# Graph attention by kind instead of by graph, a reordered software pipeline, a lag of 6 groups, and no loop

## The chip, the cores and the metric
One core of a Trainium2 chip. The metric is the time on the device in microseconds (us) of one execution of the whole program. It has five engines that run side by side and are held together by semaphores: PE (matmul), DVE (vector), ACT (scalar), POOL (here it mostly issues indirect DMAs) and SP (issues plain DMAs).

## What is computed
x is 128 graphs of 128 nodes with 128 features, float32; adj holds 0 or 1. All matrix products on features are float32.

```python
def gnn(h, adj, a0, a1, a2, a3, bias):        # h = layernorm(x)
    e_k = leaky(einsum('bid,bjd->bij', h * a_k[:, 0], h))   # k = 0..3, leaky: x or 0.2 x
    alpha = where(adj == k + 1, e_k, -big)                  # one kind for each entry
    return einsum('bij,bjd->bid', sigmoid(alpha), h) + bias
def ffn(x, gate_w, gate_b, w1, w2, w3):       # x = layernorm(x), 16 experts, hidden size 256
    probs = softmax(x @ gate_w + gate_b); take the two best, scale them to a sum of 1
    return sum over the two of p_e * ((silu(x @ w1[e]) * (x @ w2[e])) @ w3[e])
x = x + gnn(layernorm(x), ...)
x = x + ffn(layernorm(x), ...)
```

## The kernel before, in words
Work comes in 32 groups of 4 graphs (GB = 4, 512 tokens). Each token goes to two experts, so there are 32768 rows for 16 experts, packed into 271 tiles of 128 rows (TILES; 8 tiles a group, TPG, and 15 more for unfilled ends).

**Graph stage.** ACT writes the normalised rows hN (H1A, H1B, line 661). PE transposes them into bank bT (T1, line 479). ACT evacuates bT five times: four times scaled by a_k into sc (L625) and once plain into hT (L645); steps EVA, EVB, EVC. PE multiplies hT of each graph with that graph's sc of all four kinds at once, 512 columns (E01 and E23, two graphs each, L492), into the two banks of bE. DVE makes four masks, adj == k + 1 (MASK, L1009), and copies from bE into sel under each mask, 256 elements at a time (CP01, CP23, L860); sel was filled with -1e30 by POOL ahead of that (L441, part of step T1). Then the leaky step (L867), tanh on ACT (TANH), the product with hN into bT (OUT, L500 and L503), and x1 on DVE (X1, L977).

**Routing.** DVE takes the statistics of x1 (NY) and works out the norm in a chain of 13 short steps (NB); ACT writes the rows of h2 into hx (H2A and H2B, L630) and copies them for the second choice (HX, L657). PE transposes (T2, L511), ACT evacuates (H2T), PE makes the logits (LOG, L519), DVE finds the two best (LG, RA), PE the prefix sums (PREF), DVE the slots in the experts' lists (SLOT). POOL then sends 8 indirect DMAs of 128 rows a group to the expert's place in HBM: D0 to D3, two each, first choices in D0 and D1 (L449). LIST, LROW and LISTB append to the list of tiles.

**Expert stage.** SP loads a tile (L382), PE transposes it (L574), multiplies with w1 and w2 (L586), ACT makes silu (L701), DVE the product (hid, L1019), PE transposes that (L578, together with a later tile's L574, one ACT copy xh for both, L697) and multiplies with w3 (L597), ACT scales by the gate (yo, L705), and POOL stores the rows by an indirect DMA (L464). A tile passes the stages over five slots; yo has 8 buffers, xg 16. When all tiles are through, DVE adds the two rows of each token to x1, and ACT stores; the first 20 groups are summed between the last tiles, from tile 232 on, if the list allows.

**Order.** One list, ORDER, sets the program order of every engine: each engine walks it and issues its own part of each step. One walk of ORDER is one group's turn: eight slots ("F", 0) to ("F", 7), one tile each, with the graph and routing steps between. The number of a step is how many groups it lies back: ("H2A", 2) works on the group that came in two turns ago. Turn u runs the tiles from 8 (u - LAG). MIX lets DVE's open chains take steps in turn, as many rounds as its number says. FIRST_ORDER is the same without tiles, with WARM matmuls, for the first turns. Two turns (b = 0 and 1) make one period s; periods 5 to 13 are a hardware loop (LOOP) with waits against registers, the others are written out. At the end POOL sends 16 pad dispatches (PADS, L456), and SP waits for them before it loads tile 232.

Waits that matter here: H2A of a group waits until all 8 dispatches of the group two before have landed, as they read the same buffer hx (line 650):

```python
if step == "H2A":
    act.wait_ge(s_ln, (u + 3) * NORM + NORM)
    wait(act, s_disp[b], s * (2 * GB * 16))
```

and a store waits for its yo: `wait(pool, s_yo, tile(s, o) + 1)` (line 462).

Of the kernel before, what the change touches and what calls it, by code (L numbers as in the profile page):

```python
# [22 lines left out]
LAG = 7  # L23
# [23 lines left out]
def build(nc, x, adj, a0, a1, a2, a3, bias, gate_w, gate_b, w12d, w3d, out):  # L47
# [3 lines left out]
    with ExitStack() as ctx:  # L51
# [23 lines left out]
        sc = sb("sc", [P, GB, KINDS, P])  # L75
        mask = sb("mask", [P, KINDS, GB * P], U16)
# [81 lines left out]
        s_clr = sem("sel_cleared")  # L158
# [21 lines left out]
        s_disp = [sem(f"dispatched{b}") for b in range(2)]  # L180
# [30 lines left out]
        def bc(ap, shape):  # L211
# [26 lines left out]
        FIRST_ORDER = [("WARM", 16), ("LIST", 4), ("T1", 0), ("EVA", 0), ("RA", 3), ("NB", 1), ("MIX", 5), ("D3", 4),  # L238
                       ("WARM", 12), ("EVB", 0), ("MIX", 5), ("WARM", 12), ("EVC", 0), ("MIX", ALL), ("GT", 3),
                       ("WARM", 20), ("MASK", 0), ("E01", 0), ("H2A", 2), ("H2B", 2), ("LROW", 4), ("PREF", 3), ("SLOT", 3),  # L240
                       ("LISTB", 4), ("CP01", 0), ("MIX", ALL), ("PADS", 4), ("HX", 2), ("T2", 2), ("H2T", 2), ("D0", 3),
                       ("WARM", 12), ("OUT", 1), ("E23", 0), ("ADJ", -1), ("NX", -2), ("MIX", ALL), ("D1", 3), ("H1A", -1),
                       ("WARM", 12), ("X1", 1), ("CP23", 0), ("MIX", 3), ("H1B", -1), ("LOG", 2), ("D2", 3), ("WARM", 12),
                       ("MIX", ALL), ("LG", 2), ("NY", 1), ("TANH", 0), ("LOAD", 0)]
        NORMS = ("NB",)
        LAST_S = (TILES - 1 + DEPTH + TPG * LAG) // (2 * TPG)

        def walk(fn, s, first, last):

            for b in range(2):  # L250
                for step, back in (FIRST_ORDER if last < (LAG - 1) // 2 else ORDER):
# [10 lines left out]
                    if hi >= 0 and lo < (GROUPS + 1 if step in NORMS else GROUPS):  # L262
                        fn(step, s + at // 2 if at // 2 else s, at % 2, None)

        LOOP = (5, GROUPS // 2 - 2)

        def program(eng, fn):
            for s in range(LOOP[0]):
                walk(fn, s, s, s)
# [24 lines left out]
        scv = sc[:, :, :, :].rearrange("p g k i -> p (g k i)")  # L294
# [6 lines left out]
        def _(sp):  # L301
# [14 lines left out]
            def early_load(q):  # L316

                if q == FIRST_SUM:

                    sp.wait_ge(s_e, G)  # L320
# [36 lines left out]
            def body(step, s, b, c):  # L357
# [12 lines left out]
                if step == "F" and has(s, c):  # L370
                    if (c + TPG * LAG) % TPG == 0:

                        if not (isinstance(s, int) and u - 4 > GROUPS):
                            wait(sp, s_list, u - 4)
                            apart(sp)
                            wait(sp, s_disp[1 - b], (s - 2 + b) * (2 * GB * 16))
                        if isinstance(s, int) and u == GROUPS + 4:
# [28 lines left out]
        def _(pool):  # L406
# [28 lines left out]
            def body(step, s, b, c):  # L435
                u = s * 2 + b
                if step == "T1":

                    wait(pool, s_lk, u)
                    apart(pool)  # L440
                    nc.gpsimd.memset(sel[:, :], NEG).then_inc(s_clr, 1)  # L441
                if step in ("D0", "D1", "D2", "D3"):
# [5 lines left out]
                    for n in range(2 * int(step[1]), 2 * int(step[1]) + 2):  # L448
                        nc.gpsimd.indirect_dma_start(  # L449
                            out=xs[:, :], out_offset=bass.IndirectOffsetOnAxis(ap=slot[b][:, n:n + 1], axis=0),  # L450
                            in_=hx[b][:, n * ROW:(n + 1) * ROW], in_offset=None).then_inc(s_disp[b], 16)
# [21 lines left out]
        def _(pe):  # L473
# [3 lines left out]
            def body(step, s, b, c):  # L477
                u = s * 2 + b
                if step == "T1":

                    wait(pe, s_h, u + 1)
                    wait(pe, s_x1, u - 1)
# [3 lines left out]
                if step in ("E01", "E23"):  # L486

                    wait(pe, s_sc, u + 1)
                    pair = 0 if step == "E01" else 1
                    wait(pe, s_sel, (u * 2 + pair) * KINDS)  # L490
                    for g in (2 * pair, 2 * pair + 1):
                        nc.tensor.matmul(bE[:, g % 2, :], hT[:, g * P:(g + 1) * P], sc[:, g, :, :].rearrange("p k i -> p (k i)"),  # L492
                                         start=True, stop=True).then_inc(s_e, 1)
                if step == "OUT":
# [4 lines left out]
                    wait(pe, s_h2T, u)  # L499
                    nc.tensor.matmul(bT[:, :], ones[:, :], bias3[:, :], start=True, stop=False, skip_group_check=True)  # L500
                    wait(pe, s_al, u + 1)
                    for g in range(GB):
                        last = nc.tensor.matmul(bT[:, g * D:(g + 1) * D], al[:, g * P:(g + 1) * P], hN[b][:, g * D:(g + 1) * D],  # L503
                                                start=False, stop=True, skip_group_check=True)
                    last.then_inc(s_go, 1)
                if step == "T2":

                    wait(pe, s_h2, u + 1)
                    wait(pe, s_sc, (u + 3) if not (isinstance(s, int) and u + 2 >= GROUPS) else GROUPS)
                    for g in range(GB):  # L510
                        last = nc.tensor.transpose(bT[:, g * P:(g + 1) * P], hxv[b][:, 0, g, 0:D], ident[:, :])  # L511
                    last.then_inc(s_t2, 1)
                if step == "LOG":
# [3 lines left out]
                    wait(pe, s_list, u - 1)  # L517
# [15 lines left out]
                if step == "PREF":  # L533

                    wait(pe, s_rt, u * RT + 5)
                    n = GB * E
# [20 lines left out]
            def slot_f(s, b, c):  # L557
# [7 lines left out]
                if has(s, x_) or has(s, t_):  # L565
                    if (c + TPG * LAG) % TPG == 0 and not (isinstance(s, int) and u - 4 > GROUPS):

                        wait(pe, s_list, u - 4)
# [36 lines left out]
        def _(act):  # L605
# [18 lines left out]
            def scaled(k):  # L624
                nc.scalar.activation(sc[:, :, k, :], bT[:, :].rearrange("p (g i) -> p g i", g=GB), ACT.Copy,  # L625
                                     scale=acol[:, k:k + 1])
# [6 lines left out]
            def body(step, s, b, c):  # L633
                u = s * 2 + b
                if step == "EVA":

                    wait(act, s_th, u + 1)
                    wait(act, s_e, u * GB)
# [4 lines left out]
                if step == "EVC":  # L643
                    scaled(3)
                    nc.scalar.activation(hT[:, :], bT[:, :], ACT.Copy).then_inc(s_sc, 1)  # L645
# [38 lines left out]
                if step == "H2T":  # L684
                    wait(act, s_t2, u + 1)
                    wait(act, s_lg, u)
                    nc.scalar.activation(h2T[:, :], bT[:, :], ACT.Copy).then_inc(s_h2T, 1)
# [43 lines left out]
        def _(dve):  # L731
            v = nc.vector
            def parts(s, b):

                u = s * 2 + b
                x1_too = not (isinstance(s, int) and u < 1)
# [357 lines left out]
```

## Time and profile before
| | |
|---|---|
| median of 3 runs | 877.02 us (873.13 to 877.85) |
| profiled execution, its own time | 877.35 us |
| its span, first to last instruction | 875.6 us |
| granted TensorE clock, mean | 0.947 |
| busy: PE, weight loads, DVE, ACT, POOL | 737.6, 498.9, 583.0, 580.8, 562.9 us |
| HBM | 58 MB read, 45 MB written |

Busy means that the engine executes; issuing a DMA, a wait or a register instruction is not counted. Ends of matmuls are modelled, so busy PE is a little more than its work. In a group's row stand busy time and mean ns of one, and behind the last bar the idle time before them with what ended it.

### The profile page before, as it was taken

To read this page: it belongs to the slowest core of one execution; us is meant where nothing else is said; L and a number is where in the kernel's file an instruction comes from. 1 tells how busy PE (TensorE), PEld (TensorE's weight loads), DVE (VectorE), ACT (ScalarE), POOL (GpSimd) and SP (SyncE) were. 2 spreads that over 40 slices of the span, in tenths; PEclk is the share of its full clock that TensorE was granted. 3 is DMA by queue.
4 is the path that set the end of the run, shared out by engine and by line. 5 is a ranking of instruction groups with operands and counts; after the bars stand their busy time and mean duration, and the time that the engine had idled before them with its cause. 6 is when DMAs were issued, how large, how long until landed. Compare 5 with 4: busy or idle time off the path is not lost.

```text
span 875.6 us, 23015 instructions
## 1 busy us (share of the span) xinstructions
PE 737.6 (84%) x4455; PEld 498.9 (57%) x4456; DVE 583.0 (67%) x2980; ACT 580.8 (66%) x1426; POOL 562.9 (64%) x596
## 2 busy tenths in 40 slices
PE   5788679999998999999999999999998795099940
PEld 4566446666665666666666666666665573066620
DVE  5676867777776777777777777777776442045636
ACT  3554567777777777777777777777776564056730
POOL 2015536777767777777777777777777777746640
PEclk9998889999999999999999999999999999589975
DMA  8512123333333333333333333332222222189958
GB/s 303 171 53 65 53 76 93 99 98 99 97 94 97 97 97 97 97 97 98 98 97 97 97 97 97 97 98 86 75 74 81 77 77 70 52 257 314 313 182 342
DMA packets 78257, 104.08 MB, mean 119 GB/s; under 512 B 16000, under 2 KB 52864, under 8 KB 77936
## 3 DMA queue, kind: packets, MB, share of 16 engines
q1 hardware_dynamic: 56208, 59.06, 24.0%
q0 software_dynamic: 17376, 35.90, 11.4%
q10 hardware_dynamic: 4608, 8.39, 2.5%
q8 instruction: 24, 0.39, 0.2%
q14 instruction: 41, 0.34, 0.1%
HBM read 57.97 MB, written 45.32 MB: 118 GB/s over the span
## 4 chain that ended last, share of the span: by engine, by line
PE 32%; issue 20%; POOL 16%; DMA 11%; ACT 8%; DVE 3%; SPq 2%; ACTq 1%; POOLq 1%; DVEq 0%
PE bH L586 11%; POOL dispatched L449 9%; DMA dispatched<-hx,slot 7%; PE bO L597 6%; POOL expert_rows L464 6%; PE bE L492 5%; ACT hx L630 3%; PE bXH L578 3%; PE bT L503 2%; POOL dispatched L456 2%; PE bXH L574 2%; PE bT L511 2%; DMA al_h2T<-expert_rows 1%; ACT sc L625 1%; PE bR L519 1%
## 5 line engine op out<-in xcount | busy, mean ns | idle before, releaser
L464 POOL DMA_INDIRECT expert_rows<-yo,xg x271 | 268.7, 992 | 125.4 <-issue 76.0
L449 POOL DMA_INDIRECT dispatched<-hx,slot x256 | 256.2, 1001 | 104.4 <-issue 82.2
L586 PE MATMUL bH<-w,xh 128*128 x542 | 282.3, 603 | 0.5 <-DVE hid L1019 0.3
L597 PEld LDWEIGHTS bO<-w3s,xh 128*128 128x128 f32 x1084 | 161.0, 192 | 142.1 <-issue 139.2
L1019 DVE TENSOR_TENSOR hid<-sl,bH 128x256 f32<-128x256 f32 x271 | 113.6, 419 | 132.1 <-ACT sl L701 121.5
L697 ACT ACTIVATE xh<-bXH 128x384 f32<-128x384 f32 (+1 forms) x274 | 134.3, 490 | 71.2 <-PE bXH L578 58.5
L597 PE MATMUL bO<-w3s,xh 128*128 x1084 | 168.5, 278 | 3.6 <-issue 1.8
L860 DVE COPY_PREDICATED sel_lk<-mask,bE 128x256 f32<-128x256 uint16 x256 | 113.1, 442 | 59.4 <-PE bE L492 40.0
L492 PE MATMUL bE<-sc,hT 128*128 128x512 f32 x256 | 127.6, 622 | 17.3 <-ACT hT L645 14.1
L701 ACT ACTIVATE sl<-bH 128x256 f32<-128x256 f32 x271 | 105.7, 390 | 43.4 <-PE bH L586 40.3
L574 PE MATMUL bXH<-ident,xg 128*128 128x128 f32 x271 | 79.2, 292 | 44.2 <-DMA xg<-dispatched 31.9
L705 ACT ACTIVATE yo<-bO,xg 128x128 f32<-128x128 f32 x271 | 101.9, 376 | 15.6 <-PE bO L597 7.2
L578 PE MATMUL bXH<-ident,hid 128*128 128x128 f32 x542 | 104.5, 275 | 0.0
L630 ACT ACTIVATE hx<-xall,nmr,rs 128x128 f32 (+1 forms) x128 | 52.7, 483 | 71.5 <-DMA dispatched<-hx,slot 69.6
L625 ACT ACTIVATE sc<-bT,acol 128x512 f32<-128x512 f32 x128 | 83.8, 694 | 1.8 <-PE bT L484 1.3
L586 PEld LDWEIGHTS bH<-w,xh 128*128 128x128 f32 x542 | 82.8, 193 | 3.5 <-issue 3.3
L574 PEld LDWEIGHTS bXH<-ident,xg 128*128 128x128 f32 x271 | 40.9, 151 | 60.4 <-issue 38.6
L492 PEld LDWEIGHTS bE<-sc,hT 128*128 128x128 f32 x256 | 45.1, 196 | 52.4 <-issue 36.1
L578 PEld LDWEIGHTS bXH<-ident,hid 128*128 128x128 f32 x542 | 68.9, 143 | 7.2 <-issue 7.2
L630 ACT ACTIVATE hN<-xall,nmr,rs 128x128 f32 (+1 forms) x128 | 55.0, 483 | 17.4 <-PE bT L503 14.6
L750 DVE BATCH_NORM_STATS2 st<-xall 128x6 f32 (+1 forms) x256 | 55.4, 279 | 6.8 <-DMA xall<-in_x 5.4
L511 PE MATMUL bT<-ident,hx 128*128 128x128 f32 x128 | 21.7, 294 | 31.0 <-ACT hx L630 31.0
(110 smaller groups left out, 921.3 us busy)
## 6 DMA issues: line engine op xcount, KB each, us to landing
xg<-dispatched SPq DMA_DIRECT2D x271, 65.0 KB, 1.9
xall<-in_x SPq DMA_DIRECT2D x32, 256.0 KB
adji<-in_adj_t SPq DMA_DIRECT2D x32, 256.0 KB
sc<-expert_rows SPq DMA_DIRECT2D x16, 512.0 KB
out_x<-xall ACTq DMA_DIRECT2D x32, 256.0 KB
expert_rows<-yo,xg POOLq DMA_INDIRECT x271, 2.2
w<-in_w SPq DMA_DIRECT2D x1, 4096.0 KB, 14.9
dispatched<-hx,slot POOLq DMA_INDIRECT x256
```

Source lines behind the costliest of these rows:

```text
L449: nc.gpsimd.indirect_dma_start(out=xs[:, :], out_offset=bass.IndirectOffsetOnAxis(ap=slot[b][:, n:n + 1], axis=0), in_=hx[b][:, n * ROW:(n ...
L464: nc.gpsimd.indirect_dma_start(out=y[:, :], out_offset=bass.IndirectOffsetOnAxis(ap=xg[o % RING][:, D:D + 1].bitcast(U32), axis=0), in_=yo ...
L492: nc.tensor.matmul(bE[:, g % 2, :], hT[:, g * P:(g + 1) * P], sc[:, g, :, :].rearrange("p k i -> p (k i)"), start=True, stop=True).then_in ...
L574: last = nc.tensor.transpose(bXH[:, 0:P], xg[x_ % RING][:, 0:D], ident[:, :])
L578: last = nc.tensor.transpose(bXH[:, (1 + h) * P:(2 + h) * P], hid[t_ % 2][:, h * P:(h + 1) * P], ident[:, :])
L586: nc.tensor.matmul(bH[h_ % 2][:, :], xh[h_ % 2][:, 0:P], w12[:, bass.ds(e * (2 * HID), 2 * HID)], start=True, stop=True).then_inc(s_hp, 1)
L597: last = nc.tensor.matmul(bO[:, 0:D], xh[(c - 1) % 2][:, (1 + h) * P:(2 + h) * P], w3s[:, bass.ds(e * (2 * D) + h * D, D)], start=(h == 0) ...
L630: return nc.scalar.activation(into, xall[:, bass.ds(u * (GB * D) + g * D, D)], ACT.Identity, bias=nmr[:, n:n + 1], scale=rs[:, n:n + 1])
L697: nc.scalar.activation(xh[c % 2][:, lo:hi], bXH[:, lo:hi], ACT.Copy).then_inc(s_xh, 1)
L701: nc.scalar.activation(sl[h_ % 2][:, :], bH[h_ % 2][:, 0:HID], ACT.Silu).then_inc(s_sl, 1)
L860: v.copy_predicated(into, mask[:, k, pair * 2 * P:(pair + 1) * 2 * P].rearrange("p (g i) -> p g i", g=2), bE[:, :, k * P:(k + 1) * P]).the ...
L1019: v.tensor_tensor(hid[h_ % 2][:, :], sl[h_ % 2][:, :], bH[h_ % 2][:, HID:2 * HID], ALU.mult).then_inc(s_hid, 1)
```

## The change
The order of steps is new, the lag is 6, the loop is gone. E is computed by kind (E0 to E3): for one kind, four matmuls of 128 columns, one a graph, into one of bE's banks, and DVE selects by kind over all four graphs. The first kind is an add of bE and a penalty pen (0 or -1e30), so POOL's memset goes. OUT and T2 write to bE in place of bT. The dispatch semaphore is split into first choices (s_d0) and second choices (s_d1): H2A waits for the first, HX for the second. The distances of the other waits follow.

```diff
-LAG = 7
+LAG = 6
-        ORDER = [("F", 0), ("T1", 0), ("EVA", 0), ("RA", 3), ("NB", 1), ("MIX", 5), ("LIST", 4), ("D3", 4),
-                 ("F", 1), ("EVB", 0), ("MIX", 5),
-                 ("F", 2), ("EVC", 0), ("MIX", ALL), ("GT", 3),
-                 ("F", 3), ("MASK", 0), ("E01", 0), ("H2A", 2), ("H2B", 2), ("LROW", 4), ("PREF", 3),
-                 ("F", 4), ("SLOT", 3), ("LISTB", 4), ("CP01", 0), ("MIX", ALL), ("PADS", 4), ("HX", 2), ("T2", 2),
-                 ("H2T", 2), ("D0", 3),
-                 ("F", 5), ("OUT", 1), ("E23", 0), ("ADJ", -1), ("NX", -2), ("MIX", ALL), ("D1", 3), ("H1A", -1),
-                 ("F", 6), ("X1", 1), ("CP23", 0), ("MIX", 3), ("H1B", -1), ("LOG", 2), ("D2", 3),
-                 ("F", 7), ("MIX", ALL), ("LG", 2), ("NY", 1), ("TANH", 0), ("LOAD", 0)]
+        ORDER = [("F", 0), ("T1", 0), ("LISTB", 3), ("X1", 1), ("MIX", ALL), ("NY", 1), ("LOG", 2), ("EVA", 0), ("D2", 3),
+                 ("F", 1), ("LOAD", 0), ("E0", 0), ("EVB", 0), ("NB", 1), ("MIX", 8), ("D3", 3), ("PADS", 3),
+                 ("F", 2), ("E1", 0), ("EVC", 0), ("LG", 2), ("RA", 2), ("CP0", 0), ("MIX", ALL), ("HX", 2),
+                 ("F", 3), ("E2", 0), ("CP1", 0), ("MIX", ALL), ("H2A", 1),
+                 ("F", 4), ("E3", 0), ("PREF", 2), ("CP2", 0), ("MIX", ALL), ("GT", 2), ("H2B", 1), ("ADJ", -1),
+                 ("F", 5), ("CP3", 0), ("SLOT", 2), ("MIX", ALL), ("H1A", -1),
+                 ("F", 6), ("T2", 1), ("LIST", 2), ("MIX", ALL), ("MASK", -1), ("TANH", 0), ("D0", 2),
+                 ("F", 7), ("OUT", 0), ("LROW", 2), ("NX", -2), ("MIX", ALL), ("H2T", 1), ("H1B", -1), ("D1", 2)]
+        FIRST_ORDER = [step for step in ORDER if step[0] != "F"]
+        for at in range(len(FIRST_ORDER) - 1, -1, -1):
+            if FIRST_ORDER[at][0] in ("T1", "E0", "E1", "E2", "E3", "T2", "LROW"):
+                FIRST_ORDER.insert(at, ("WARM", 10))
...
-            with eng.Fori(LOOP[0], LOOP[1]) as s:
-                walk(fn, s, LOOP[0], LOOP[1] - 1)
-            for s in range(LOOP[1], LAST_S + 1):
+            for s in range(LAST_S + 1):
                 walk(fn, s, s, s)
...
-                if step == "T1":
-
-                    wait(pool, s_lk, u)
-                    apart(pool)
-                    nc.gpsimd.memset(sel[:, :], NEG).then_inc(s_clr, 1)
...
-                    for g in (2 * pair, 2 * pair + 1):
-                        nc.tensor.matmul(bE[:, g % 2, :], hT[:, g * P:(g + 1) * P], sc[:, g, :, :].rearrange("p k i -> p (k i)"),
-                                         start=True, stop=True).then_inc(s_e, 1)
+                    k = int(step[1])
+                    wait(pe, s_sc, u * KINDS + k + 1)
+                    if k == 0:
+                        wait(pe, s_x1, u)
+                    elif k == 1:
+                        wait(pe, s_h2T, u - 1)
+                    wait(pe, s_sel, u * KINDS + k - 1)
+                    for g in range(GB):
+                        last = nc.tensor.matmul(bE[:, k % 2, g * P:(g + 1) * P], hT[:, g * P:(g + 1) * P], sc[:, k, g * P:(g + 1) * P],
+                                                start=True, stop=True)
+                    last.then_inc(s_e, 1)
...
                     if step == "H2A":
-                        act.wait_ge(s_ln, (u + 3) * NORM + NORM)
-                        wait(act, s_disp[b], s * (2 * GB * 16))
+                        act.wait_ge(s_ln, (u + 2) * NORM + NORM)
+                        wait(act, s_d0[b], s * (GB * 16))
...
                 if step == "HX":
                     wait(act, s_h2, u + 1)
+                    wait(act, s_d1[b], s * (GB * 16))
...
-                    v.copy_predicated(into, mask[:, k, pair * 2 * P:(pair + 1) * 2 * P].rearrange("p (g i) -> p g i", g=2),
-                                      bE[:, :, k * P:(k + 1) * P]).then_inc(s_sel, 1)
+                if k == 0:
+                    wait(dve, s_lk, u)
+                    wait(dve, s_mask, u + 1)
+                    v.tensor_tensor(sel, bE[:, 0, :], pen[:, :], ALU.add).then_inc(s_sel, 1)
+                else:
+                    wait(dve, s_sel, u * KINDS + k)
+                    apart(dve)
+                    v.copy_predicated(sel, mask[:, k - 1, :], bE[:, k % 2, :]).then_inc(s_sel, 1)
...
                     wait(dve, s_adjb, u + 1)
-                    for k in range(KINDS):
-                        last = v.tensor_single_scalar(mask[:, k, :], adjb[:, :], float(k + 1), ALU.is_equal)
+                    wait(dve, s_sel, u * KINDS)
+                    v.tensor_scalar(pen[:, :], adjb[:, :], 1.0, NEG, ALU.not_equal, ALU.mult)
+                    for k in range(1, KINDS):
+                        last = v.tensor_single_scalar(mask[:, k - 1, :], adjb[:, :], float(k + 1), ALU.is_equal)
```

## Rows read from the trace of the kernel before

**Rows 1.** The page's 40 slices of the span, PE and POOL.
```profile
PE   5788679999998999999999999999998795099940
...
POOL 2015536777767777777777777777777777746640
```

**Rows 2.** Windows: busy us (count) of PE, PEld, DVE, ACT, POOL; clock, DMA share, GB/s.
```profile
10.60:122.50 111.90, 85.79 (x802) 63.78 (x800) 79.79 (x431) 58.22 (x118) 33.23 (x37) 0.91 0.34 115
86.18:101.61 15.43, 13.03 (x140) 9.94 (x137) 12.76 (x81) 9.20 (x19) 5.38 (x6) 1.00 0.18 57
275.42:493.34 217.92, 207.60 (x1170) 137.42 (x1170) 163.73 (x893) 171.57 (x432) 163.53 (x170) 1.00 0.33 97
580.47:667.55 87.08, 82.11 (x470) 54.62 (x468) 63.82 (x348) 65.94 (x169) 65.36 (x68) 1.00 0.26 78
645.82:742.78 96.96, 80.17 (x471) 55.97 (x469) 48.02 (x271) 57.94 (x150) 72.45 (x75) 0.96 0.24 74
767.97:875.60 107.63, 71.88 (x372) 48.08 (x372) 58.26 (x104) 50.57 (x125) 47.95 (x43) 0.83 0.85 284
```

**Rows 3.** Groups by line on POOL, ten turns, 275.42 to 493.34.
```profile
L449 POOL DMA_INDIRECT dispatched<-hx,slot x80 | 80.7, 1009 | 23.0 <-issue 19.0 <-ACT yo L705 4.0
L464 POOL DMA_INDIRECT expert_rows<-yo,xg x80 | 77.4, 968 | 31.4 <-issue 21.3 <-ACT hx L657 10.1
```

**Rows 4.** Timeline of POOL in a written-out turn, 627.5 to 637 us.
```profile
628.99 0.54 POOL L441 MEMSET sel_lk<- 128x512 f32 x1
629.70 1.03 POOL L449 DMA_INDIRECT dispatched<-hx,slot  x1 [0.17 <-issue]
...
636.75 0.97 POOL L464 DMA_INDIRECT expert_rows<-yo,xg  x1 [0.94 <-ACT hx L657]
```

**Rows 5.** Groups by line on ACT, the same ten turns: H2A and H2B.
```profile
L630 ACT ACTIVATE hx<-xall,nmr,rs 128x128 f32 x40 | 16.5, 482 | 21.0 <-DMA dispatched<-hx,slot 21.0
```

**Rows 6.** Lines L697, L456 (first and last start), and ACT's timeline at 767.97.
```profile
L697 ACT ACTIVATE xh<-bXH x274: 261/491/547, 122.5 to 840.2; 128x384 f32<-128x384 f32 x134, 128x128 f32<-128x128 f32 x2, 128x256 f32<-128x256 f32 x1
...
L456 POOL DMA_INDIRECT dispatched<-padx,pslot x16: 967/968/971, 742.8 to 761.9; - x16
...
767.97 0.49 ACT L697 ACTIVATE xh<-bXH 128x384 f32<-128x384 f32 x1 [31.18 <-PE bXH L578]
```

**Rows 7.** Timeline of PE in one turn, and the group of E's weight loads.
```profile
204.69 0.30 PE L574 MATMUL bXH<-ident,xg 128*128 128x128 f32 x1
...
206.36 0.27 PE L574 MATMUL bXH<-ident,xg 128*128 128x128 f32 x1
...
221.52 1.05 PE L503 MATMUL bT<-hN,al_h2T 128*128 128x128 f32 x8
222.41 1.88 PE L492 MATMUL bE<-sc,hT 128*128 128x512 f32 x4
224.13 0.27 PE L574 MATMUL bXH<-ident,xg 128*128 128x128 f32 x1
...
L492 PEld LDWEIGHTS bE<-sc,hT 128*128 128x128 f32 x256 | 45.1, 196 | 52.4 <-issue 36.1
```

**Rows 8.** Groups by line on DVE, the same ten turns: select, masks, leaky step.
```profile
L860 DVE COPY_PREDICATED sel_lk<-mask,bE 128x256 f32<-128x256 uint16 x80 | 35.4, 443 | 15.9 <-PE bE L492 10.0 <-DVE sel_lk L860 1.5 <-issue 1.3
...
L1009 DVE TENSOR_SCALAR mask<-adjb 128x512 uint16<-128x512 bf16 x40 | 10.2, 317 | 0.0
L867 DVE SCALAR_TENSOR_TENSOR sel_lk<-sel_lk 128x512 f32<-128x512 f32 x10 | 6.9, 692 | 0.3
```

**Rows 9.** DMA queues by kind, 230 to 570 (first two rows), then 580 to 668.
```profile
q1 hardware_dynamic: 21736, 16.09, 18.7%
q0 software_dynamic: 7976, 16.47, 13.4%
...
q8 instruction: 5, 0.08, 0.5%
q14 instruction: 10, 0.08, 0.4%
```

More of the change, by code:

```diff
@@ L179, in build @@
         s_list = sem("list_appended")
-        s_disp = [sem(f"dispatched{b}") for b in range(2)]
+        s_d0 = [sem(f"first_choices_dispatched{b}") for b in range(2)]
+        s_d1 = [sem(f"second_choices_dispatched{b}") for b in range(2)]
         s_padi = sem("pad_slots")
@@ L238, in build @@
[L238 to L244, printed above, removed]
@@ L250, in walk @@
             for b in range(2):
-                for step, back in (FIRST_ORDER if last < (LAG - 1) // 2 else ORDER):
+                for step, back in (FIRST_ORDER if last < LAG // 2 else ORDER):
                     if step == "F":
@@ L261, in walk @@
                     lo, hi = 2 * first + at, 2 * last + at
-                    if hi >= 0 and lo < (GROUPS + 1 if step in NORMS else GROUPS):
+                    if hi >= 0 and lo < GROUPS:
                         fn(step, s + at // 2 if at // 2 else s, at % 2, None)
-        LOOP = (5, GROUPS // 2 - 2)
         def program(eng, fn):
-            for s in range(LOOP[0]):
-                walk(fn, s, s, s)
-            with eng.Fori(LOOP[0], LOOP[1]) as s:
-                walk(fn, s, LOOP[0], LOOP[1] - 1)
-            for s in range(LOOP[1], LAST_S + 1):
+            for s in range(LAST_S + 1):
                 walk(fn, s, s, s)
@@ L371, in body @@
                     if (c + TPG * LAG) % TPG == 0:
-                        if not (isinstance(s, int) and u - 4 > GROUPS):
-                            wait(sp, s_list, u - 4)
+                        if not (isinstance(s, int) and u - 3 > GROUPS):
+                            wait(sp, s_list, u - 3)
                             apart(sp)
-                            wait(sp, s_disp[1 - b], (s - 2 + b) * (2 * GB * 16))
-                        if isinstance(s, int) and u == GROUPS + 4:
+                            wait(sp, s_d0[b], (s - 1) * (GB * 16))
+                            apart(sp)
+                            wait(sp, s_d1[b], (s - 1) * (GB * 16))
+                        if isinstance(s, int) and u == GROUPS + 3:
                             sp.wait_ge(s_pads, 16 * E)
@@ L481, in body @@
                     wait(pe, s_h, u + 1)
-                    wait(pe, s_x1, u - 1)
+                    wait(pe, s_sc, u * KINDS)
                     for g in range(GB):
@@ L498, in body @@
                         pe.wait_ge(s_bias, 8)
-                    wait(pe, s_h2T, u)
-                    nc.tensor.matmul(bT[:, :], ones[:, :], bias3[:, :], start=True, stop=False, skip_group_check=True)
+                    wait(pe, s_sel, u * KINDS + KINDS - 1)
+                    nc.tensor.matmul(bE[:, 0, :], ones[:, :], bias3[:, :], start=True, stop=False, skip_group_check=True)
                     wait(pe, s_al, u + 1)
                     for g in range(GB):
-                        last = nc.tensor.matmul(bT[:, g * D:(g + 1) * D], al[:, g * P:(g + 1) * P], hN[b][:, g * D:(g + 1) * D],
+                        last = nc.tensor.matmul(bE[:, 0, g * D:(g + 1) * D], al[:, g * P:(g + 1) * P], hN[b][:, g * D:(g + 1) * D],
                                                 start=False, stop=True, skip_group_check=True)
@@ L508, in body @@
                     wait(pe, s_h2, u + 1)
-                    wait(pe, s_sc, (u + 3) if not (isinstance(s, int) and u + 2 >= GROUPS) else GROUPS)
+                    wait(pe, s_sel, KINDS * (u + 2) if not (isinstance(s, int) and u + 2 > GROUPS) else KINDS * GROUPS)
                     for g in range(GB):
-                        last = nc.tensor.transpose(bT[:, g * P:(g + 1) * P], hxv[b][:, 0, g, 0:D], ident[:, :])
+                        last = nc.tensor.transpose(bE[:, 1, g * P:(g + 1) * P], hxv[b][:, 0, g, 0:D], ident[:, :])
                     last.then_inc(s_t2, 1)
@@ L516, in body @@
                     wait(pe, s_so, u * SO)
-                    wait(pe, s_list, u - 1)
+                    wait(pe, s_list, u)
                     for g in range(GB):
@@ L535, in body @@
                     wait(pe, s_rt, u * RT + 5)
+                    wait(pe, s_list, u)
                     n = GB * E
@@ L565, in slot_f @@
                 if has(s, x_) or has(s, t_):
-                    if (c + TPG * LAG) % TPG == 0 and not (isinstance(s, int) and u - 4 > GROUPS):
-                        wait(pe, s_list, u - 4)
+                    if (c + TPG * LAG) % TPG == 0 and not (isinstance(s, int) and u - 3 > GROUPS):
+                        wait(pe, s_list, u - 3)
                     wait(pe, s_xh, tile(s, c))
@@ L637, in body @@
                     wait(act, s_th, u + 1)
-                    wait(act, s_e, u * GB)
+                    wait(act, s_e, u * KINDS)
+                    nc.scalar.activation(hT[:, :], bT[:, :], ACT.Copy)
                     scaled(0)
@@ L735, in parts @@
                 u = s * 2 + b
-                x1_too = not (isinstance(s, int) and u < 1)
+                x1_too = not (isinstance(s, int) and u < 0)
                 x_too = not (isinstance(s, int) and u + 2 >= GROUPS)
@@ L990, in body @@
                                     bc(gbr[:, None, :], [P, GB, E]), ALU.add).then_inc(s_rt, 1)
-                if step == "CP01":
-                    chains.append(select(s, b, 0))
-                if step == "CP23":
-                    chains.append(select(s, b, 1))
+                if step in ("CP0", "CP1", "CP2", "CP3"):
+                    chains.append(select(s, b, int(step[2])))
                 if step == "LIST":
@@ L1054, in _ @@
             in_turn([norm_b(-1, 1), constants()])
+            body("MASK", 0, 0, None)
             program(dve, body)
```

52 lines of the change are left out of this document (20 added, 32 removed).

## The prediction, made before the run
> **What bounds the kernel now.** Read the page's slices first [rows 1]: PE stands at 9 tenths (once 8) and POOL at 7 (once 6) from the seventh slice to the thirtieth, then PE falls to nothing in the 35th while POOL stays at 7. So two engines are candidates in the middle, and near the end something makes PE wait although work is left. Then the windows [rows 2], which cut the span into stages. I call a turn one pass through ORDER for one b: one group of four graphs and eight F slots. Seven turns pass before the first tile (10.60 to 122.50, 111.9 us, 16.0 us each); the ten turns from 275.42 to 493.34 take 217.92 us, 21.8 us each; after the last group's first turn (667.55) only experts and leftovers remain, and from 767.97 to the end 107.6 us go to the last 39 tiles and the sums.
>
> In a middle turn PE is busy 20.8 us, DVE 16.4, ACT 17.2, POOL 16.4 [rows 2]. POOL's 16.4 is misleading: its 160 indirect DMAs in ten turns are busy 158.1 us, but ahead of nearly each stand 0.30 us of issue [rows 3, 4], so they follow each other at 1.27 us. Sixteen of them (8 dispatches, 8 expert stores) plus the memset fill 21.3 us of 21.8. What is left is one wait a turn [rows 4]: the store at 636.75 starts 0.64 us later than the usual 0.30. The circle behind it is seen on ACT [rows 5]: H2A waits 21.0 us in ten turns for the dispatch of its own buffer. H2A (slot 3) asks for all eight dispatches of two groups before, whose last two are issued in slot 0 of the same turn (D3); POOL is behind by then, ACT stands, the expert output of slot 4 comes late, and POOL starves. **POOL's queue, closed into a circle by H2A, sets the 21.8 us.** PE only fills the time.
>
> The hole at the end is POOL's too: the 16 pad dispatches start at 742.8 and the last at 761.9, and tile 232 may not be loaded before they have landed, so ACT waits 31.18 us until 767.97 [rows 6].
>
> **The change, part by part.**
>
> *1. Start.* LAG 6 puts the first tile after six turns. A turn without tiles that has all its graph work and no long wait takes 15.4 us (the window 86.18 to 101.61, DVE busy 12.8 of it) [rows 2]. The new order runs part of DVE's chains alone instead of interleaved, and has more links (E2 waits for CP0, E3 for CP1), but drops work and the wait of H2A for the fresh D3; fewer WARM matmuls (70 for 96 a turn) hide in PE's idle time. I keep 15.4: ACT's first scaling, where the first window begins, at 10.6 [rows 2] plus 6 x 15.4 is 103, in place of 122.5 [rows 6]. Bounds: 14.3 us a turn (DVE's busy 12.8 and 1.5 of waits) gives 96, 16.9 (a new link of 1.5 us exposed) gives 112.
>
> *2. The middle turn on POOL.* The memset leaves (0.54 and its 0.17 of issue, 0.7 us) [rows 4]. H2A now waits for the first choices only (D0 and D1, slots 6 and 7 of the turn before), four slots of slack for ACT where there were three and two dispatches fewer in between; HX has a whole turn. The wait of about 0.5 us a turn should go. POOL's floor is 80.7 + 77.4 + 160 x 0.30 us in ten turns, that is 20.6 us a turn [rows 3].
>
> *3. The middle turn on PE.* E by kind makes 16 matmuls of 128 columns of 4 of 512. OUT has the same form as the new ones: its 8 passes run from 221.52 to 222.41, 0.11 us a pass; two old matmuls (4 passes) run from 222.41 to 224.13, 0.43 a pass [rows 7]. So 32 x 0.11 = 3.6 us against 8 x 0.43 = 3.4: plus 0.1 to 0.2 us. PE's busy time of 20.8 a turn includes modelled tails; a bare tile slot is 1.67 us from start to start (204.69 to 206.36) [rows 7]. PE's own floor is therefore at most 20.9 us.
> The row that tells is the OUT row, where 8 weight loads were no obstacle. The Trainium skill (TensorE: Matmul & The Clock Gate, LDWEIGHTS) says that a weight load takes P / 1.2 ns, 107 ns for 128 columns, which would just match the 0.11 us pass; by an estimate from that page, were the loads added instead of overlapped, 24 more of them would cost 2.6 us a turn.
>
> *4. The middle turn on DVE and ACT.* Eight predicated copies of 256 at 0.44 us (3.5 us) become three of 512 and an add of 512. Not shown in the trace; the nearest rows bound them: no less than one copy of 256 (0.44), no more than two (0.89), and I take 0.69, as the 512-element operation on f32 at L867 measures [rows 8]. That is 2.8 us. The masks lose one of 0.32 us and gain a penalty of f32 output (0.32 to 0.69) [rows 8]. DVE ends near 16 us of the turn: cover of 4 us. But its work is bunched: LIST, MASK and NX stand in slots 6 and 7 behind CP3, SLOT and the leaky step of slot 5; hid of slot 7 may come up to 1 us late for PE's next transposes. ACT's work is unchanged.
> So POOL's floor is 20.6, PE's 20.9, DVE's bunching 0 to 1 more. I take **20.9 us a turn**, nearest to what two engines show; the ends are 20.6 and 21.8 (nothing gained).
>
> *5. No loop, constant waits.* Four written-out turns (580.47 to 667.55) take 87.08 us, 21.77 each, the looped ten 21.79 each [rows 2]. The written-out stretch fetches instructions (15 packets), the looped one has none in 340 us [rows 9], at the same pace: I cost it at nothing, hidden behind POOL's queue; without that cover 0.02 us a turn either way, by the difference of the rows.
> The Trainium skill (Runtime: NRT & Kernel Launch, Instruction fetch mechanics) says that sequential fetch is hidden and a taken branch to a page not held stalls; by that rule removing the back jumps could only help, and the sum without loop would be the same or a few us less.
>
> *6. From the last group's turn to the pads.* Before, turn 31 starts at 645.82 and the pads at 742.8: 97.0 us for 74 DMAs and one memset [rows 2]. Counted by ORDER: from slot 0 of turn 31 to the pads (turn 35, slot 4) POOL has 34 dispatches and 37 stores, and it was 3 behind. Now the pads stand in turn 34, slot 1, with 28 dispatches and 26 stores ahead, 3 behind again: 57 x 1.27 = 72.5 us. PE is busy less in that stretch than POOL is with its issue gaps (PE 80 of 97 us, POOL all of it), so POOL sets it.
>
> *7. Pads to end.* From the pads' start to ACT's copy of tile 232 was 25.2 us (742.8 to 767.97), and from there 107.6 us to the end, with the DMA engines at 0.85 [rows 2, 6]. Both stay: same tiles, same early sums. The six stores still open behind the pads (three before) hold SP's first y load about 1 us: +1.
>
> **The sum.** First tile 103; turns 6 to 30, 25 x 20.9 = 522.5, gives 625.5; pads at 698.0; tile 232 at 723.2; end at 830.8 + 1 = 832. Span before: 875.6, profiled execution 877.35, so 1.8 us lie around it; it is 0.3 us above the median of 877.02. Predicted: 832 + 1.8 = **834 us**, minus 43. Of these 19.5 come from the start, 0.8 from the middle (25 turns of 20.9 for 24 that took 523.3), 24.5 from the shorter queue to the pads (72.5 for 97.0), less the 1 us.
> The gain hangs on POOL: moving the tiles one turn earlier helps because dispatches and stores, which POOL does one after another, begin earlier and with fewer holes.
>
> **Rivals.**
> *A. The period does not shrink.* DVE's bunched slots 5 to 7 or ACT's new order take the place of H2A's wait and a turn stays at 21.8. For: PE idles only 1 us a turn now, so any 1 us wait shows. Against: DVE and ACT have 4 us each. Time: 834 + 25 x 0.9 = 857. Chance 0.18.
> *B. The start gives the turn back.* The new chain (E2 after CP0, E3 after CP1, lk, TANH, OUT, X1) is exposed while no tile fills PE, so six turns last as long as seven did: first tile at 122. For: every step of it is in one turn now, and PE's clock in this stage is 0.91 [rows 2], it could fall further with fewer WARM matmuls (it has two levels, 1.2 and 2.4 GHz). Against: DVE has LIST, MASK and NX to do between lk and X1. Time: 834 + 19 = 853. Chance 0.08.
> *C. Weight loads surface: slower.* The place is E0 to E3 on PE, 32 loads for 8. A load lasts 0.20 us by its row [rows 7]; if the 24 more stood alone, a turn would need 20.9 + 4.7 = 25.6 us: 834 + 25 x 4.7 = 952; at half of that, 893. It decides from 1.7 us a turn on (43 / 25). Against it the OUT row. Chance 0.05.
> *D. All floors met.* 20.6 a turn and 14.3 at the start: 834 - 7.5 - 7 = 820. Chance 0.14.
> *E. The change does not do what it says:* POOL is no bound once H2A is free and PE paces everything at its bare slots, so that POOL's relief is idle time; then the pads still wait for POOL's 57 DMAs. This gives 834 to 840 and is inside the forecast.
> The forecast itself, 20.7 to 21.3 a turn and a start of 98 to 108, has 0.55.
>
> **Range and chances.** A and B reach to 857, D to 820; both joined with the bounds give 812 to 860, which leaves out C, and A with B together. A measurement of this kernel can tell 0.5%, 4.4 us. Faster by more: all but C and some of the unforeseen, 0.93; within: 0.02; slower: 0.05.
>
> **What the profile after would show.** Right: no memset on POOL; 16 indirect DMAs a turn at 1.27 us with no idle released by ACT; the hx group on ACT with hardly any wait for the dispatch; the first xh copy near 103; pads from about 698; the stretch after tile 232 again 108 us. Wrong in step 3: PE passes of E over 0.11 us apart. Wrong in step 4: hid (DVE) released late by masks or list steps, PE's bXH transposes waiting for DVE. Wrong in step 1: turns over 16 us before the first tile, with PE or DVE waiting for the selects. Wrong in step 5: waits called issue on all engines at once, in turns that ran looped before. Wrong in step 7: the last stage longer than 110 us.

## The result and the profile after
The changed kernel takes 831.7 us in the median (831.0 to 837.4, 4 runs) against 875.4: a ratio of 0.9515, 95% interval 0.9463 to 0.9567. Measured a second time, on six runs beside other kernels, it was 0.9479 (0.9442 to 0.9516). The profiled execution took 831.6 us, its span 829.8.

The same stages as in [rows 2], by the windows of the changed kernel (columns as there). They are: before the first tile, turns 6 to 30, turn 31 to the pads, pads to tile 232, and the rest.

```profile
10.60:100.09 89.49, 72.00 (x770) 67.30 (x774) 71.02 (x371) 50.56 (x105) 26.44 (x26) 0.94 0.40 138
100.09:620.47 520.38, 505.66 (x3479) 398.35 (x3505) 414.73 (x2136) 439.15 (x1071) 395.27 (x393) 1.00 0.34 100
620.47:696.90 76.43, 66.41 (x397) 48.33 (x396) 36.89 (x193) 47.69 (x119) 58.07 (x60) 0.96 0.26 80
696.90:722.16 25.26, 0.91 (x4) 0.94 (x5) 0.00 (x0) 0.00 (x0) 19.32 (x20) 0.52 0.17 55
722.16:829.80 107.64, 70.37 (x372) 47.49 (x371) 58.17 (x104) 50.52 (x125) 50.60 (x45) 0.83 0.85 287
```

| | before | forecast | after |
|---|---|---|---|
| first tile (copy xh) | 122.5 | 103 | 100.1 |
| a middle turn | 21.8 | 20.9 | 520.38 / 25 = 20.8 |
| first pad | 742.8 | 698.0 | 696.9 |
| copy of tile 232 | 768.0 | 723.2 | 722.2 |
| from there to the end | 107.6 | 108.6 | 107.6 |

The circle through H2A is gone. The groups on ACT and POOL over ten turns (265.05 to 472.46) answer to [rows 5] and [rows 3]:

```profile
L622 ACT ACTIVATE hx<-xall,nmr,rs 128x128 f32<-128x128 f32 x40 | 17.4, 483 | 0.0
```
```profile
L451 POOL DMA_INDIRECT expert_rows<-yo,xg x78 | 81.5, 1045 | 23.8 <-issue 20.4 <-ACT yo L698 3.4
L436 POOL DMA_INDIRECT dispatched<-hx,slot x80 | 78.0, 974 | 24.4 <-issue 21.0 <-ACT yo L698 3.4
```

The wait for the dispatch ahead of H2A went from 21.0 us to nothing. On POOL the idle time is 0.30 us a DMA and no more, also where it is put down to yo: in these ten turns POOL never starves. But the stores' mean rose from 968 to 1045 ns. The timelines of POOL and DVE in turn 21 show which store pays:

```profile
426.26 0.97 POOL L451 DMA_INDIRECT expert_rows<-yo,xg  x1 [0.30 <-issue]
427.53 1.69 POOL L451 DMA_INDIRECT expert_rows<-yo,xg  x1 [0.30 <-issue]
```
```profile
428.08 0.41 DVE L999 TENSOR_SCALAR pen<-adjb 128x512 f32<-128x512 bf16 x1
428.42 0.68 DVE L1001 TENSOR_SCALAR mask<-adjb 128x512 uint16<-128x512 bf16 x3
```

The store that lies beside the penalty and the masks lasts 0.72 us longer. From 265 to 600 us 13 stores in 16 turns are lengthened so, by 0.4 to 0.9 us; six more DMAs are lengthened beside other work of DVE, most of them beside the leaky step (L858) and what follows it. And PE now meets POOL at another place, at the head of the next turn (timeline of PE):

```profile
414.20 1.06 PE L483 MATMUL bE<-sc,hT 128*128 128x128 f32 x8
415.09 0.27 PE L567 MATMUL bXH<-ident,xg 128*128 128x128 f32 x1
...
430.74 0.30 PE L567 MATMUL bXH<-ident,xg 128*128 128x128 f32 x1 [1.04 <-DMA xg<-dispatched]
```

SP may load a turn's first tile only when D3 of the group four back has landed. POOL issued that one at 424.99 and SP the load at 428.00, so PE stood 1.04 us. Over turns 6 to 30 PE stood 10.3 us so:

```profile
PE bXH L567 <- DMA xg<-dispatched: 10.3, 11, 3.1
```

The three numbers are us in total, times, and the longest. The first of the three rows above is a part of E by kind, and it ends where the second begins: 8 passes in 0.89 us, 0.11 a pass, as the OUT row had promised [rows 7].

### The profile page after: what moved, and what is told of

It is laid out like the page before. It is cut to its first block, busy times and chain, and to the rows that moved or that the text cites. A ratio compares the mean times of both kernels' runs of the same rounds, so it can differ in the third digit from the quotient of the medians.

```text
span 829.8 us, 21608 instructions
## 1 busy us (share of the span) xinstructions
PE 717.8 (87%) x5035; PEld 564.6 (68%) x5067; DVE 586.2 (71%) x2840; ACT 591.5 (71%) x1426; POOL 555.1 (67%) x564
## 4 chain that ended last, share of the span: by engine, by line
PE 45%; POOL 16%; issue 14%; DMA 10%; DVE 3%; ACT 2%; SPq 1%; POOLq 0%; DVEq 0%; ACTq 0%
PE bH L579 17%; PE bO L590 9%; POOL expert_rows L451 7%; PE bE L483 7%; POOL dispatched L436 7%; DMA dispatched<-hx,slot 4%; PE bXH L571 4%; DMA xg<-dispatched 3%; PE bXH L567 3%; DMA al_h2T<-expert_rows 2%; PE bR L511 2%; POOL dispatched L443 2%; PE bE L495 1%; PE bT L471 1%; ACT yo L698 1%
## 5 line engine op out<-in xcount | busy, mean ns | idle before, releaser
L451 POOL DMA_INDIRECT expert_rows<-yo,xg x271 | 282.2, 1042 | 100.5 <-issue 77.6
L436 POOL DMA_INDIRECT dispatched<-hx,slot x256 | 252.0, 984 | 137.5 <-issue 84.3
L590 PEld LDWEIGHTS bO<-w3s,xh 128*128 128x128 f32 x1084 | 163.6, 193 | 137.8 <-issue 136.4
L483 PE MATMUL bE<-sc,hT 128*128 128x128 f32 x1024 | 140.2, 281 | 1.3 <-ACT sc L618 1.0
L483 PEld LDWEIGHTS bE<-sc,hT 128*128 128x128 f32 x1024 | 127.9, 196 | 3.7 <-ACT sc L618 2.4
L698 ACT ACTIVATE yo<-bO,xg 128x128 f32<-128x128 f32 x271 | 99.6, 367 | 20.2 <-PE bO L590 8.4
L852 DVE COPY_PREDICATED sel_lk<-mask,bE 128x512 f32<-128x512 uint16 x96 | 70.2, 731 | 43.0 <-PE bE L483 42.4
L622 ACT ACTIVATE hx<-xall,nmr,rs 128x128 f32<-128x128 f32 x128 | 55.7, 484 | 20.5 <-DVE nmr L786 13.2
L743 DVE BATCH_NORM_STATS2 st<-xall 128x6 f32<-128x128 f32 x256 | 55.3, 275 | 4.7 <-DMA xall<-in_x 4.4
L622 ACT ACTIVATE hN<-xall,nmr,rs 128x128 f32<-128x128 f32 x128 | 55.9, 491 | 2.8 <-DVE nmr L786 2.8
L495 PE MATMUL bE<-hN,al_h2T 128*128 128x128 f32 x256 | 35.3, 282 | 11.0 <-ACT al_h2T L670 9.6
```

The lines of the kernel that those rows point to most:

```text
L436: nc.gpsimd.indirect_dma_start(out=xs[:, :], out_offset=bass.IndirectOffsetOnAxis(ap=slot[b][:, n:n + 1], axis=0), in_=hx[b][:, n * ROW:(n ...
L451: nc.gpsimd.indirect_dma_start(out=y[:, :], out_offset=bass.IndirectOffsetOnAxis(ap=xg[o % RING][:, D:D + 1].bitcast(U32), axis=0), in_=yo ...
L483: last = nc.tensor.matmul(bE[:, k % 2, g * P:(g + 1) * P], hT[:, g * P:(g + 1) * P], sc[:, k, g * P:(g + 1) * P], start=True, stop=True)
L590: last = nc.tensor.matmul(bO[:, 0:D], xh[(c - 1) % 2][:, (1 + h) * P:(2 + h) * P], w3s[:, bass.ds(e * (2 * D) + h * D, D)], start=(h == 0) ...
L622: return nc.scalar.activation(into, xall[:, bass.ds(u * (GB * D) + g * D, D)], ACT.Identity, bias=nmr[:, n:n + 1], scale=rs[:, n:n + 1])
L698: nc.scalar.activation(yo[o_ % YRING][:, :], bO[:, 0:D], ACT.Copy, scale=xg[o_ % RING][:, D + 1:D + 2]).then_inc(s_yo, 1)
```

## The experiments
Ratios are to the kernel before, run in the same rounds; the changed kernel's own is 0.9515 or 0.9479, the second from a control beside b_flat, b_split_flat and e_pads_sp2. No control of the changed kernel ran beside the others, so differences to it are given as a range from both of its ratios. One hundredth is 8.8 us.


> The changed kernel as it is, on this chip and in these rounds, as the base for the other three: ratio to before 0.946 to 0.957.

**H2A waits for all dispatches again** (e_h2a_all).
```diff
                         wait(act, s_d0[b], s * (GB * 16))
+                        apart(act)
+                        wait(act, s_d1[b], s * (GB * 16))
```


> The changed kernel, but H2A waits for all eight dispatches of two groups before again (second choices too). Theory (POOL's queue, closed into a circle by H2A, cost 0.5 us a turn before; the split of the semaphore opened it): D3 now stands in slot 1 of the same turn, two slots ahead of H2A, and POOL stores 4 to 9 us after the outputs are ready, so ACT must stand 1 to 3 us a turn and the time rises by 20 to 60 us, to 852 to 890, with idle time before the hx group released by the dispatch DMA. Rival (the split does nothing; the gain is the lag and the order alone): within 4 us of 832.


Measured: 915.0 us, ratio 1.0408 (1.0365 to 1.0452), slower than the kernel before and by more than forecast. The hx group on ACT, 265 to 600 us:
```profile
L622 ACT ACTIVATE hx<-xall,nmr,rs 128x128 f32<-128x128 f32 x56 | 24.5, 488 | 62.7 <-DMA dispatched<-hx,slot 62.7
```
That is 4.5 us a turn, and a turn takes 23.3 to 24.5 in this stretch. In the new order the whole gain hangs on the split: without it H2A stands two slots behind D3, where it stood three before, and the time is 79 to 82 us longer. The rival is out.

**The split alone, in the kernel before** (b_split): s_d0 and s_d1 as in the change, H2A on the first, HX on the second, order and lag as before.
```diff
-                        wait(act, s_disp[b], s * (2 * GB * 16))
+                        wait(act, s_d0[b], s * (GB * 16))
...
+                    wait(act, s_d1[b], s * (GB * 16))
```


> The kernel before with one part of the change alone: the dispatch semaphore split in first and second choices, H2A waiting for the first (D0, D1 of the turn before), HX for the second (D3, slot 0 of the same turn, one slot later than H2A stands). Theory (POOL plus the circle sets 21.8 us; POOL's floor with its memset is 21.3): 0.4 to 0.5 us a turn over 25 turns, 10 to 13 us less, ratio 0.985 to 0.989 to the kernel before; the wait ahead of the hx group (21 us in ten turns) under 5. Rival (HX takes over the wait one step later): ratio 0.997 to 1.003, the wait stands ahead of L657 instead.


Measured: 0.9908 (0.9874 to 0.9941), a smaller gain than the theory gave and a larger one than the rival. The wait is gone, also ahead of HX, but each pass of the loop has a turn of 23.8 us and one of 20.7. The long ones begin so on DVE:
```profile
442.01 0.86 DVE L754 BATCH_NORM_STATS2 st<-xall 128x6 f32 x4
446.45 0.42 DVE L1024 TENSOR_TENSOR hid<-sl,bH 128x256 f32<-128x256 f32 x1 [3.57 <-issue]
```
and PE waits for that hid. The queues between 230 and 570 us now hold instruction packets, where [rows 9] had none:
```profile
q14 instruction: 37, 0.30, 0.3%
```

**The same without the loop** (b_split_flat), and **the kernel before without the loop** (b_flat):
```diff
-            with eng.Fori(LOOP[0], LOOP[1]) as s:
-                walk(fn, s, LOOP[0], LOOP[1] - 1)
-            for s in range(LOOP[1], LAST_S + 1):
+            for s in range(LAST_S + 1):
```


> The kernel before with the semaphore split of b_split and no loop. In b_split every second turn took 23.8 us and the others 20.7; in the long ones DVE stood 3.6 us at the loop's head and five instruction packets were fetched per pass, where the loop of before fetched none. Theory (the loop's code on DVE no longer fits what is held, so that each back jump refetches; the split itself is worth more than it showed): all turns 20.7 to 21.3, 12 to 25 us less than before, ratio 0.972 to 0.986. Rival (the long turns come from the order, DVE's bunched steps): they stay without the loop, ratio 0.988 to 0.994 as in b_split.

> The kernel before with its loop written out and nothing else changed. Theory (fetching is hidden when the code is straight, and in the kernel before H2A's circle covers what the sequencers do): within 3 us of before, ratio 0.996 to 1.003; its turns 10 to 27 stay at 21.7 to 21.9 us. Rival (the back jump costs in every period): 10 us or more less, ratio under 0.99.


Measured: b_split_flat 0.9671 (0.9642 to 0.9699), a larger gain than forecast, with turns of 20.6 to 21.1, one of 21.7 and one of 24.4; b_flat 1.0026 (1.0002 to 1.0050), turns of 21.4 to 22.1 with one of 27.3. So writing the loop out is worth nothing by itself, yet 0.024 with the split, whose waits lengthen the loop's code. And the circle's price is read here: 21.8 less 20.7 is 1.1 us a turn, with POOL's memset still there. The 20.7 is what POOL's queue needs by itself: 16 DMAs of 1.27 us and 0.40 for the memset (e_memset, below).

**The loop back in the changed kernel** (e_loop).
```diff
-            for s in range(LAST_S + 1):
+            with eng.Fori(LOOP[0], LOOP[1]) as s:
+                walk(fn, s, LOOP[0], LOOP[1] - 1)
+            for s in range(LOOP[1], LAST_S + 1):
```


> The changed kernel with periods 5 to 13 as a hardware loop again, waits against registers. Theory (sequencers' work is hidden, instruction fetch too): within 3 us of the changed kernel, ratio to before 0.948 to 0.955, turn pattern unchanged. Rival (the loop's back jump and register waits cost): more than 5 us above, ratio over 0.957, in turns 10 to 27 alone.


Measured: 0.9437 (0.9387 to 0.9486), 830.4 us, a little under the theory's range. That is not slower than the changed kernel and overlaps its second interval; the profile has turns of 20.2 to 21.1 in the loop and no instruction packet from 230 to 560 us. This order's loop does not refetch; for the change as a whole the missing loop is neutral.

**One memset a turn on POOL** (e_memset).
```diff
+                if step == "T1":
+                    wait(pool, s_clr, u)
+                    apart(pool)
+                    nc.gpsimd.memset(scratch[:, :], NEG).then_inc(s_clr, 1)
```


> The changed kernel plus a memset of 128x512 on POOL in each turn's T1 (an unused buffer, no one waits for it). Theory (POOL's queue sets the middle turn, 20.7 us): 0.7 us a turn from turn 6 to 33 comes on top, 28 x 0.7 = 20 us, so 848 to 854. Rival (PE sets it, busy 20.4 of 20.7 us): POOL has room, under 5 us more, 832 to 837.


Measured: 0.9597 (0.9555 to 0.9639), 7 to 10 us more, between the theory and the rival. The timeline of POOL says why:
```profile
427.54 0.97 POOL L457 DMA_INDIRECT expert_rows<-yo,xg  x1 [0.30 <-issue]
428.51 0.54 POOL L434 MEMSET scratch<- 128x512 f32 x1
429.21 0.97 POOL L442 DMA_INDIRECT dispatched<-hx,slot  x1 [0.16 <-ACT yo L704]
```
From DMA to DMA it is 1.67 us with the memset between and 1.27 without: 0.40 us, not 0.7, since the next DMA's issue runs beside the memset. Turns 6 to 30 took 530.5 us, 21.2 each, 0.4 above the changed kernel: the whole price shows, as it must where POOL is the bound. PE's waits for a tile load grew with it, from 10.3 us to 17.5.

**0.89 us more on PE a turn** (e_pe_more), E3's matmuls twice.
```diff
-                    for g in range(GB):
+                    for g in (list(range(GB)) * 2 if k == 3 else range(GB)):
```


> The changed kernel with the four matmuls of E3 issued twice: 0.89 us more PE work a turn, same result. Rival (PE sets the turn): 26 x 0.89 = 23 us more, 853 to 857. Theory (POOL sets it, PE's bare work is 20.2 us and becomes the bound only with 21.1): 21.1 - 20.7 = 0.4 us a turn, 6 to 13 us more, 838 to 845; the wait for the tile's DMA ahead of slot 0 goes.


Measured: 0.9628 (0.9592 to 0.9663), 10 to 13 us more, the theory's side. Its turns are 20.96 and 21.45 us by turns with hardly any spread, and PE no longer waits for a tile load: here PE sets the turn. Less 0.89, the shorter ones are 20.07 us, PE's bare turn in the new order. The changed kernel has turns of 20.07 and 20.5 too; its others are up to 1.9 above 20.0, and one is 3.8 above, with a wait of 3.1 us for a tile load. The granted clock fell only behind that wait (0.99 in that turn, 0.93 in the next). Every second turn is 0.5 us longer in both kernels without such a wait; why, no run shows.

**Masks left out after the first group** (e_no_masks): masks and penalty of later groups are written in 2 columns only, so this kernel does not compute their kinds.
```diff
+                    w = GB * P if u == 0 else 2
-                        last = v.tensor_single_scalar(mask[:, k - 1, :], adjb[:, :], float(k + 1), ALU.is_equal)
+                        last = v.tensor_single_scalar(mask[:, k - 1, 0:w], adjb[:, 0:w], float(k + 1), ALU.is_equal)
```


> The changed kernel with masks and penalty written in full for the first group only, 2 columns afterwards; what is left out is the masks of groups 1 to 31. In the changed kernel's trace one store a turn lasts 1.6 us in place of 0.97, mostly one that lies beside these four operations of DVE. Theory (DVE's mask operations hold up POOL's indirect DMA, and POOL sets the turn): the stores' mean falls from 1045 to near 970 ns, a turn to PE's floor of 20.3 us from 20.8, 8 to 13 us less, ratio to before 0.936 to 0.943. Rival (chance overlap, or PE sets the turn): within 3 us of the changed kernel, ratio 0.948 to 0.955.


Measured: 0.9301 (0.9256 to 0.9345), 16 to 19 us less, more than forecast. The stores on POOL are back at their bare length; of the dispatches some stay longer, beside the leaky step (265 to 600 us):
```profile
L436 POOL DMA_INDIRECT dispatched<-hx,slot x132 | 130.0, 985 | 40.3 <-issue 34.2 <-ACT yo L698 6.1
L451 POOL DMA_INDIRECT expert_rows<-yo,xg x130 | 125.9, 969 | 39.6 <-issue 35.7 <-ACT yo L698 4.0
```
Turns 6 to 30 took 507.9 us, 20.3 each. That is 12.5 us; the start gave 2 more. So DVE's four short operations cost the change 0.5 us a turn. PE's waits for a tile load in these turns tell how much of it goes through POOL:
```profile
PE bXH L567 <- DMA xg<-dispatched: 4.0, 6, 1.1
```
They fell from 10.3 to 4.0 us, half of the 12.5. The other half is not POOL's queue seen at the tile load: in turns 8, 10 and 12 no tile load is late in either kernel, yet they take 20.62, 20.50 and 20.63 us in the changed kernel and 20.04 here. In turn 8 of the changed kernel DVE made hid right behind the masks, and PE's weight load waited for it:
```profile
138.88 0.20 PEld L571 LDWEIGHTS bXH<-ident,hid 128*128 128x128 f32 x2 [0.19 <-DVE hid L1011]
```
So DVE's own time (1.1 us a turn) has a part in it. How large, no run shows. Nor are these 20.3 us PE alone: in the fence above POOL's 262 DMAs fill all of the 335 us, at 1.28 us each or 20.5 a turn, and only 9 of the 25 turns are PE's bare 20.04 us.

The Trainium skill (DMA: Bandwidth & Descriptors, SWDGE vs HWDGE vs iDMA) says that GpSimd writes its DMA descriptors to SBUF, and that DVE locks it out there while it runs in a two-port mode. The 1.69 us store and this run agree with it as far as they go; which mode DVE was in, they do not show.

**Lag 7 in the new order** (e_lag7).
```diff
-LAG = 6
+LAG = 7
-                        if isinstance(s, int) and u == GROUPS + 3:
+                        if isinstance(s, int) and u == GROUPS + 4:
```


> The changed kernel with the lag put back to 7 (tiles start in turn 7, the wait for the pads in turn 36, still ahead of tile 232). Theory (what the end costs is the number of POOL's transfers ahead of the pads, and that stays at 57; one turn without tiles, 15 us, replaces a middle turn of 20.8, and 8 tiles more are left behind the pads): pads start near 690, tile 232 near 725, total 3 to 8 us above the changed kernel, ratio to before 0.955 to 0.961. Rival (the lag is what brings the gain, the later first tile moves the end with it): 15 to 20 us above, ratio 0.969 to 0.975.


Measured: 0.9592 (0.9549 to 0.9636), 7 to 10 us more, which lies in the theory's range of ratios. First tile 116.9, first pad 695.0 (690 forecast), tile 232 at 728.1 (725). The pads come even 1.9 us earlier than with lag 6; what is lost are the tiles and stores left behind them. The lag alone is worth at most 10 of the 44 us.

**Pads on SP's queue**, behind its last tile load, and off POOL's (e_pads_sp; e_pads_sp2 puts two behind each tile load of turn 34).
```diff
-                    pool.wait_ge(s_padi, 2)
-                    for e in range(E):
-                        nc.gpsimd.indirect_dma_start(
...
+                            sp.wait_ge(s_padi, 2)
+                            for e in range(E):
+                                at = sp.value_load(pslot[0:1, e:e + 1].bitcast(I32), min_val=0, max_val=E * CAP)
+                                sp.dma_start(xs[bass.ds(at, P), :], padx[:, e, :]).then_inc(s_pads, 16)
```


> The changed kernel with the 16 pad transfers issued by SP as plain DMAs at register addresses, ahead of its wait for tile 232, in place of 16 indirect DMAs on POOL. Theory (the hole of 28 us at tile 232 is POOL's queue: dispatches up to 696.9, then 20.3 us of pads): tile 232 may go when D3 of the last group has landed, near 700, ACT's copy of it near 703 in place of 722; the rest stays 107 to 109 us: 812 to 816. Rival (the list or the last route holds tile 232, or SP's 16 transfers take as long as POOL's): 825 to 832.

> The changed kernel with the pads on SP, two after each tile load of turn 34, in place of all 16 behind the last of them, where they took 17.6 us and held tile 232 until 709. Theory (the dispatches of the last group, landed near 698, are then the last condition): ACT's copy of tile 232 at 700 to 704, 5 to 9 us less than with all 16 together, 811 to 818 us, ratio to before 0.920 to 0.930. Rival (interleaved, they hold back the tile loads of turn 34 by as much as they save): 817 to 823.


Measured: e_pads_sp 820.2 us, ratio 0.9327 (0.9292 to 0.9361), between theory and rival; e_pads_sp2 820.6 us, 0.9319 (0.9291 to 0.9346), its rival's number. ACT's hole at tile 232 in e_pads_sp:
```profile
709.45 0.49 ACT L688 ACTIVATE xh<-bXH 128x384 f32<-128x384 f32 x1 [13.84 <-PE bXH L569]
```
13.8 us in place of 26.2, so at least 12.4 us of the hole were POOL's queue. But SP needs 1.1 us a transfer and begins only at 686.8, behind its last tile load; interleaved, each tile load of turn 34 comes every 3.4 us and PE slows with them, which was the rival. The two versions are equal within their intervals, and they are the fastest that compute the reference in full, 13 to 17 us below the changed kernel.

## Why the prediction was right
The time (834 for 831.7) and all five marks of the table lie within 3 us, and the reason, POOL's serial queue with H2A's circle, was shown by e_h2a_all, b_split_flat, e_memset and e_pads_sp. In its steps there are misses, and the middle turn came out near its forecast by luck. By steps:

1. *Start.* 14.9 us a turn for 15.4; 100 for 103. PE's granted clock there was 0.94, it did not fall with fewer WARM matmuls. Rival B is out. But the 19.5 us that the forecast gives to the start are not what the lag is worth, and its reason, that dispatches and stores begin a turn earlier, does not hold to the end: with lag 7 the pads start at 695.0 (e_lag7), no later than here.
2. *POOL's turn.* Two terms were mis-sized. The memset costs 0.40 us, not 0.7 (e_memset); H2A's wait cost 1.1 us, not 0.5 (b_split_flat). I had read the wait off POOL's own idle row, 0.64 us. And a third was missing: the four mask operations give back 0.5 us a turn (e_no_masks), half of it seen as PE's waits for tile loads. The forecast's gain is 0.9 us a turn; measured are 1.5 for the two terms, less 0.5, that is 1.0. Rival E, for which POOL's relief is idle time, is out by e_memset.
3. *PE.* E's pass is 0.11 us as forecast; PE's bare turn is 20.04 us, under the bound of 20.9. Rival C is out: the trace has 0.89 us for 8 loads and 8 passes. By the load of 107 ns in the Trainium skill (TensorE: Matmul & The Clock Gate, LDWEIGHTS), added instead of overlapped, the turn would by estimate have been 2.6 us longer; here the loads overlap.
4. *DVE.* A predicated copy of 512 took 0.73 us (0.69 taken), the penalty 0.41. The step's mechanism, hid behind the masks and late for PE, shows in the trace only as a few short waits, 0.19 us at most. The 20.8 came near my 20.9 by terms that I did not have: PE's bare 20.04, 0.4 us a turn of waits for a tile load (10.3 us in 25 turns), and a first slot that is longer in every second turn, whose cause is open. That is luck. Rival A's 21.8 did not come; rival D's 20.6 was reached only without the masks (20.3).
5. *Loop.* Neutral, as costed; but that fetching is hidden is not the whole of it: the loop of b_split fetches and pays.
6. *To the pads.* 57 DMAs were forecast to take 72.5 us; the stretch took 76.4. Turn 31 began 5 us earlier than forecast (620.5 for 625.5) and the pads 1 us (696.9 for 698.0), because POOL was 6 DMAs behind PE there and not 3: the trace has 60 from 620.47 to the pads, where ORDER has 54, and 60 x 1.27 is 76.2 us.
7. *The end.* 107.6 us as before, tile 232 25.3 us behind the first pad for 25.2. The extra 1 us for SP's first y load did not show.

Of the 44 us the split with straight code gives 29 when it is put into the kernel before (b_split_flat), and the lag 7 to 10 when it is put last. What is left, 3 to 10, falls to the order, E by kind and the memset, less what the masks cost; these were not taken apart. Such shares hold for their order alone: taken out of the changed kernel, the split is worth 79 to 82 us (e_h2a_all).

## What to carry to other kernels
Count the issue gaps: an engine busy 16.4 of 21.8 us can be the bound if each of its DMAs takes 0.3 us more before it starts. Where a serial queue is the bound, ask which wait of another engine is released by the queue's newest entry, and make it wait for an older one. When such a circle is opened, look for the next place where the queue is met (here a tile load at the turn's head), and for what other engines do to the queue's own operations.

## What the runs showed of the hardware
- A loop can come to be fetched anew in every pass. Before, there was no instruction packet in 340 us of the loop, nearly eight passes; with the split's few waits added, about five a pass and up to 3.6 us of DVE standing at the loop's head, and with the loop written out the long turns are gone (b_split_flat). The Trainium skill (Runtime: NRT & Kernel Launch, Instruction fetch mechanics) says that a taken branch to a page not held forces a fetch before execution goes on; b_split agrees; in the kernel before and in e_loop the same branch is taken and nothing is fetched.
- An indirect DMA on POOL took 1.69 us in place of 0.97 beside four DVE tensor_scalar operations of 1.1 us together; without these, the stores' mean fell from 1045 to 969 ns.
- A memset between two indirect DMAs costs POOL 0.40 us where it lasts 0.54.
